# Ternary feed-forward: squares moved from GpSimd to ScalarE, rounding to VectorE, and column sums over pairs

### Which function is being tuned?

```python
def _ternary_linear(x, w):
    alpha = jnp.mean(jnp.abs(w))
    w_t = jnp.sign(w) * (jnp.abs(w) > 0.5 * alpha).astype(w.dtype)
    w_q = w + jax.lax.stop_gradient(w_t - w)
    d = x.shape[-1]
    rms = jnp.sqrt(jnp.sum(x * x, axis=-1, keepdims=True)) / jnp.sqrt(jnp.asarray(d, x.dtype))
    x_norm = x / (rms + EPS)
    return jnp.einsum('bsd,fd->bsf', x_norm, w_q)
h = jax.nn.gelu(_ternary_linear(x, w_up), approximate=False)
return _ternary_linear(h, w_down)
...
x = x + _L0_xattn_ref(_layernorm(x, axis=-1), ctx_768, ...)
x = x + _L0_ffn_ref(_layernorm(x, axis=-1), ...)
x = x + _L1_xattn_ref(_layernorm(x, axis=-1), ctx_768, ...)
x = x + _L1_ffn_ref(_layernorm(x, axis=-1), L1_ffn_w_up, L1_ffn_w_down)
```

### Which lines change?

The squares are made by ScalarE (activation Square) into hidden_sq, now four buffers. The rounding to act_hi is made by VectorE as a copy, ahead of its subtraction. VectorE adds the squares of two neighbouring units into one of two hidden_sq_sum buffers, one add per pair in place of three per chunk. TensorE sums the columns of each pair, 8 sets of four matmuls in place of 4; they write to the same PSUM columns, and the two pairs of a chunk accumulate there. GpSimd has no work left in the stage.

```diff
--- before.py
+++ after.py
@@ -187,7 +187,7 @@
         oT = yT
         x1.close()
         sb = sb_in(stack)
-        hsq = sb("hidden_sq", [P, 2, W])
+        hsq = sb("hidden_sq", [P, 4, W])
         hsum = sb("hidden_sq_sum", [P, 2, W])
 
         def unit(t):
@@ -467,20 +467,6 @@
             o1_low(NC - 2)
             o1_low(NC - 1)
 
-            for u in range(NC * KT):
-                pool.wait_ge(g_done, u + 1)
-                n, m = divmod(u, KT)
-                c = n * (KT - 1) + m - 1
-                if m == 0:
-                    if n >= 2:
-                        pool.wait_ge(ss_done, n - 1)
-                    o = hsum[:, n % 2, :]
-                else:
-                    if c >= 2:
-                        pool.wait_ge(gadd_done, c - 1)
-                    o = hsq[:, c % 2, :]
-                pool.tensor_tensor(o, act_f[:, u % 4, :], act_f[:, u % 4, :], ALU.mult).then_inc(gsq_done, 1)
-
 
         @block.scalar
         def _(act):
@@ -738,14 +724,13 @@
                 act.wait_ge(u_done, u + 1)
                 if u >= 4:
                     act.wait_ge(gl_done, u - 3)
-                    act.wait_ge(gsq_done, u - 3)
                 nc.scalar.activation(act_f[:, u % 4, :], ps[:, 4 + u % 2, :], ACT.Gelu).then_inc(g_done, 1)
 
-            def tern_high(u):
+            def tern_square(u):
                 act.wait_ge(g_done, u + 1)
                 if u >= 4:
-                    act.wait_ge(Y2_done, u - 3)
-                copy(act_hi[:, u % 4, :], act_f[:, u % 4, :]).then_inc(gh_done, 1)
+                    act.wait_ge(gadd_done, (u - 4) // 2 + 1)
+                nc.scalar.activation(hsq[:, u % 4, :], act_f[:, u % 4, :], ACT.Square).then_inc(gsq_done, 1)
 
             def tern_out(n):
                 act.wait_ge(Y2_done, KT * (n + 1))
@@ -753,14 +738,14 @@
 
             def tern_rms(n0, n1):
 
-                act.wait_ge(ss_done, n1)
+                act.wait_ge(ss_done, n1 * KT // 2)
                 i = slice(n0 * TC, n1 * TC)
                 nc.scalar.activation(row_std[:, i], ps[:, 0, i], ACT.Sqrt, scale=1.0 / FF).then_inc(std_done, 1)
 
             for u in range(NC * KT + 3):
                 if u < NC * KT:
                     gelu(u)
-                    tern_high(u)
+                    tern_square(u)
                 if u == NC * KT:
                     tern_rms(0, NC - 1)
                 if u >= 3 and (u - 3) % KT == KT - 1:
@@ -1048,21 +1033,27 @@
             ln_low(4)
 
 
-            def add_squares(u):
-                n, m = divmod(u, KT)
-                if m == 0:
-                    return
-                c = n * (KT - 1) + m - 1
-                dve.wait_ge(gsq_done, u + 1)
-                if m > 1:
-                    dve.wait_ge(gadd_done, c)
-                nc.vector.tensor_tensor(hsum[:, n % 2, :], hsum[:, n % 2, :], hsq[:, c % 2, :], ALU.add).then_inc(gadd_done, 1)
+            def tern_high(u):
+
+                dve.wait_ge(g_done, u + 1)
+                if u >= 4:
+                    dve.wait_ge(Y2_done, u - 3)
+                nc.vector.tensor_copy(act_hi[:, u % 4, :], act_f[:, u % 4, :]).then_inc(gh_done, 1)
+
+            def add_pair(v):
+
+                dve.wait_ge(gsq_done, 2 * v + 2)
+                if v >= 2:
+                    dve.wait_ge(ss_done, v - 1)
+                a, b = 2 * v % 4, (2 * v + 1) % 4
+                nc.vector.tensor_tensor(hsum[:, v % 2, :], hsq[:, a, :], hsq[:, b, :], ALU.add).then_inc(gadd_done, 1)
 
             for u in range(NC * KT + 1):
                 if u < NC * KT:
+                    tern_high(u)
                     low(gh_done, gl_done, u)
-                if u:
-                    add_squares(u - 1)
+                if u and u % 2 == 0:
+                    add_pair(u // 2 - 1)
             def tern_add(n0, n1):
 
                 dve.wait_ge(std_done, 1 if n0 == 0 else 2)
@@ -1447,14 +1438,15 @@
                 mm(o, w, chunk(xT_hi, n), start=True, stop=False)
                 mm(o, w, chunk(xT_lo, n), start=False, stop=True).then_inc(u_done, 1)
 
-            def sum_squares(n):
-
-                pe.wait_ge(gadd_done, (KT - 1) * (n + 1))
+            def sum_pair(v):
+
+                n = v // (KT // 2)
+                pe.wait_ge(gadd_done, v + 1)
                 if n == NC - 1:
                     pe.wait_ge(std_done, 1)
                 for k in range(TC):
-                    last = mm(ps[:, 0, n * TC + k:n * TC + k + 1], hsum[:, n % 2, k * P:(k + 1) * P], ones_col[:],
-                              start=n == 0 and k == 0, stop=True, skip_group_check=True)
+                    last = mm(ps[:, 0, n * TC + k:n * TC + k + 1], hsum[:, v % 2, k * P:(k + 1) * P], ones_col[:],
+                              start=v == 0 and k == 0, stop=True, skip_group_check=True)
                 last.then_inc(ss_done, 1)
 
             def down(u):
@@ -1473,8 +1465,8 @@
                     down(u - 2)
                 if u == 4:
                     pe.wait_ge(ln_lo, 4 * NC)
-                if u >= 4 and u % KT == KT - 1:
-                    sum_squares(u // KT - 1)
+                if u >= 4 and u % 2 == 0:
+                    sum_pair(u // 2 - 2)
                 if u >= 2 * KT and u % KT == 0:
                     turn_back(Y2_copied, u // KT - 2, u // KT - 1)
             turn_back(Y2_copied, NC - 1, NC)
```

### Where does the old version spend its time?

The page is one execution under the profiler, slowest core; times in us unless marked ns, Lnnn a source line. Parts: engine busy times, 40 slices in busy tenths (PEclk is TensorE's granted clock), DMA queues, the critical chain, the costliest instruction groups (busy, mean ns, idle before and its releaser), DMA issues.

```text
span 1268.2 us, 16191 instructions
## 1 busy us (share of the span) xinstructions
PE 1182.9 (93%) x5418; PEld 886.1 (70%) x5418; DVE 872.7 (69%) x1352; ACT 717.4 (57%) x892; POOL 285.9 (23%) x181
## 2 busy tenths in 40 slices
PE   2899999999999999999999999999997899789857
PEld 2677777777777777777777777777776566567635
DVE  6676766666777666667676666676766677757588
ACT  3455556566555565665555656655565444444664
POOL 5422221332111111221111112211111000355324
PEclk9899999999999999999999999999998999879976
DMA  5000000000000000000000000000000000000001
GB/s 163 19 19 19 3 9 0 0 0 0 0 0 0 0 0 0 0 0 0 0 0 0 0 0 0 0 0 1 1 1 1 1 1 1 1 1 1 1 0 34
DMA packets 9109, 8.73 MB, mean 7 GB/s; under 512 B 3026, under 2 KB 7828, under 8 KB 8980
## 3 DMA queue, kind: packets, MB, share of 16 engines
q1 hardware_dynamic: 4756, 6.40, 1.6%
q10 hardware_dynamic: 4320, 1.90, 0.6%
HBM read 7.25 MB, written 1.05 MB: 7 GB/s over the span
## 4 chain that ended last, share of the span: by engine, by line
PE 82%; DVE 10%; ACT 3%; issue 3%; DMA 1%; POOL 1%; ACTq 0%; DVEq 0%; POOLq 0%
PE ps L1090 21%; PE ps L1092 20%; PE ps L1091 20%; PE ps L1123 9%; PE ps L1361 3%; PE ps L1245 2%; PE ps L1376 2%; PE ps L1097 2%; DVE max_part L841 2%; PE ps L1130 1%; DMA x_tok<-in_x_dram 1%; DVE act_lo L973 1%; DVE hidden_sq_sum L1059 1%; PE ps L1299 1%; DVE x_centred L800 1%
## 5 line engine op out<-in xcount | busy, mean ns | idle before, releaser
L539 ACT ACTIVATE p_hi<-ps 128x1024 fp32r<-128x1024 f32 x256 | 263.1, 1028 | 348.7 <-PE ps L1092 348.7
L841 DVE TENSOR_REDUCE max_part<-ps 128x1 f32<-128x512 f32 x512 | 336.7, 684 | 82.0 <-PE ps L1123 81.6
L417 POOL TENSOR_TENSOR p_lo<-p_full,p_hi 128x1024 fp32r<-128x1024 f32 x64 | 152.1, 2400 | 715.5 <-ACT p_full L545 715.5
L545 ACT ACTIVATE p_full<-ps 128x1024 f32<-128x1024 f32 x256 | 260.9, 1019 | 0.0
L850 DVE TENSOR_TENSOR p_lo<-p_full,p_hi 128x1024 fp32r<-128x1024 f32 x192 | 241.4, 1257 | 27.3 <-ACT p_full L545 27.2
L1123 PE MATMUL ps<-ctxT_hi,q_hi 96*128 96x512 f32 x512 | 204.7, 410 | 6.5 <-DVE max_part L841 5.4
L1090 PE MATMUL ps<-p_hi,ctx_hi 128*97 128x512 f32 x512 | 205.4, 401 | 1.7 <-POOL p_lo L417 1.1
L1090 PE MATMUL ps<-q_hi,ctxT_hi 97*128 97x512 f32 x512 | 206.1, 403 | 0.5 <-ACT p_full L545 0.5
L1092 PE MATMUL ps<-q_hi,ctxT_lo 97*128 97x512 f32 x512 | 202.6, 396 | 0.0
L1092 PE MATMUL ps<-p_hi,ctx_lo 128*97 128x512 f32 x512 | 202.4, 395 | 0.0
L1091 PE MATMUL ps<-q_lo,ctxT_hi 97*128 97x512 f32 x512 | 202.0, 395 | 0.0
(11 more groups left out here) (239 smaller groups left out, 1345.4 us busy)
## 6 DMA issues: line engine op xcount, KB each, us to landing
weight_stage<-in_w_dram SPq DMA_DIRECT2D x3, 576.0 KB, 3.7
x_tok<-in_x_dram ACTq DMA_DIRECT2D x4, 256.0 KB, 12.1
out_dram<-x_tok SPq DMA_DIRECT2D x4, 256.0 KB, 2.3
ctxT<-in_ctxT_dram SPq DMA_DIRECT2D x1, 768.0 KB, 8.7
ctx_k<-in_ctx_dram ACTq DMA_DIRECT2D x1, 768.0 KB, 11.3
wq0T<-in_wq_dram SPq DMA_DIRECT2D x1, 512.0 KB, 3.6
wo<-in_wo_dram SPq DMA_DIRECT2D x1, 512.0 KB, 10.1
wk0T<-in_wk_dram SPq DMA_DIRECT2D x1, 384.0 KB, 4.9
```

The lines of the kernel that those rows point to most:

```text
L417: pool.tensor_tensor(p_lo[:, j % 4, :], p_f[:, j % 2, :], f32(p_hi[:, j % 4, :]), ALU.subtract).then_inc(pl_pool_done, 1)
L539: nc.scalar.activation(p_hi[:, j % 4, :], src, ACT.Exp, scale=SCORE0).then_inc(ph_done, 1)
L545: nc.scalar.activation(p_f[:, j % 2, :], src, ACT.Exp, scale=SCORE0).then_inc(pf_done, 1)
L841: nc.vector.reduce_max(mx_part[:, k // NC, k % NC:k % NC + 1], ps[:, max_bank(k, first), :], axis=AX).then_inc(mx_read, 1)
```

### How long did it take before?

| what | value |
|---|---|
| median of 3 runs | 1269.48 us (1269.29 to 1274.58) |
| span of the profiled execution | 1268.2 us |
| mean granted TensorE clock | 0.965 |
| PE (TensorE matmul) busy | 1182.9 us, 93% |
| DVE (VectorE) busy | 872.7 us, 69% |
| ACT (ScalarE) busy | 717.4 us, 57% |
| POOL (GpSimd) busy | 285.9 us, 23% |
| chain that ended last | PE 82%, DVE 10%, ACT 3%, issue 3% |

### What was expected?

The prediction took VectorE and GpSimd together to set the last stage's pace; 2.5 us from the pace and 2.7 us from the tail, less about 1 us given back, were netted as 4.5 us, giving 1265.0 us, range 1260.5 to 1270.0.

### Did it help?

The edit saved 0.61% of the run time.

The changed kernel takes 1263.44 us (median of 4 runs, 1262.09 to 1266.07) against 1270.86 us for the kernel before in the same comparison (4 runs, 1269.29 to 1274.58). The ratio is 0.9939, 95% interval 0.9923 to 0.9955: 0.61% faster, within 0.45 to 0.77%.

What follows compares the result with a forecast made beforehand.

Steps and rivals of the forecast that it cites:

- GpSimd's squares slow VectorE: Last stage: a VectorE subtraction takes 0.68 us with GpSimd idle, up to 1.52 us beside a GpSimd square; 21 us of squares go.
- The chances: Whole kernel: faster by over 0.5% 0.32, within 0.5% 0.58, slower by over 0.5% 0.10.
- the pace, 1.65 us per unit: Last stage, first to last Gelu: 1.82 us per unit falls to about 1.65, so the last Gelu comes 2.5 us earlier.
- three engines near 1.5 us per unit: Last stage: VectorE 1.5 us, ScalarE 1.4 us, TensorE about 1.5 us at full clock; coupled in order, about 1.65 us.
- TensorE at 1.5 us: Last stage, full clock: four matmuls 0.23 us apart and doubled column sums, 0.95 us a set, about 1.5 us per unit.
- VectorE at 1.5 us: Last stage, per unit: one subtraction (0.68), half an add (0.34) and one rounding copy (about 0.43) need 1.5 us.
- Rounding as a copy of 0.43 us: VectorE, last stage: 0.29 us for a 256-element copy, doubled without its fixed part, gives about 0.43 us.
- The tail, 2.7 us: After the last Gelu: VectorE's 5 us backlog shrinks to square, table load and root, about 2.3 us; another 2.7 us gained.
- About 1 us given back by TensorE's slower stretches: Last stage: slower TensorE stretches take back about 1 us of the gain.
- The way to a slower kernel that was named: Clock at half for most of the last stage: TensorE needs 2.8 us per unit, time about 1277 us; slower-by-over-0.5% chance 0.10.
- Square under Gelu's table: ScalarE, last stage: Square shares Gelu's table, which no row shows; otherwise thirty-two loads would add 41 us, held unlikely.
- The sums over pairs: Last stage: counted as half an add (0.34 us) per unit on VectorE and twice the column sums on TensorE.

### Why was the prediction right, and where a term was off?

**The main cause.** The kernel became 0.61% faster (1263.44 us against 1270.86, interval 0.45 to 0.77%) because GpSimd no longer runs in the last stage, where it and VectorE had taken turns. With the squares alone put back on GpSimd the changed kernel took 1275.75 us, 12.3 us more. With sixteen products on GpSimd that nothing reads or waits for, it took 1275.23 us, 11.8 us more, and 1273.68 us when unused matmuls also kept TensorE's clock at 1.00. Both cost more than the whole gain, since VectorE now has the rounding as well. VectorE's subtraction of 128x512 takes 0.69 us with GpSimd idle and 1.52 us in turns with it. The Trainium skill, "SBUF — State Buffer", section "Who interferes with whom", says that a VectorE instruction with two SBUF inputs contends with a GpSimd instruction that reads SBUF, and that a copy in a 2-port mode contends with GpSimd too: whichever comes first keeps the shared port pair for the whole instruction, and the other blocks. The trace agrees in direction for both kinds: the cast went from 0.42 to 1.26 us. The turns are shorter than the lengths would make them one after the other: 1.29 us from the start of a slowed cast to the next start, against 0.42 + 1.04 = 1.46 us, and 1.44 us for an add or a subtraction, against 0.69 + 1.04 = 1.73 us. So part of the two lengths still overlaps; which part, no run shows.

**GpSimd's squares slow VectorE: right.** The prediction said that VectorE and GpSimd set the pace together and that VectorE's slow instructions would go with the squares, which it read from VectorE's durations and the squares beside them. The subtraction's mean went from 1053 to 692 ns, and came back to 1051 ns with the squares put back.

**Forecast of 1265.0 us, measured 1263.44: right in direction and range, too small in size.** The forecast gain was 4.5 us on 1269.48 (its terms, 2.5 us from the pace and 2.7 us from the tail less 1 us given back, add up to 4.2); measured was 0.61% of 1270.86, which is 7.8 us (5.7 to 9.8). The chances leaned to a change within 0.5%, and it was above that.

**The term that was mis-sized: the pace, 1.65 us per unit.** The last Gelu was to come 2.5 us earlier relative to the first; it came 6.2 us earlier, at 1.40 us per unit (21.0 us over 15 steps). The forecast took three engines near 1.5 us per unit and added 0.15 us for their being coupled. Two things were missed, of about the same size. First, the start: the first five Gelus began 1.15 us apart, as fast as ScalarE gets through a Gelu and a square, because the buffers were free and TensorE had no column sums yet; over those four steps that is 2.0 us less than at 1.65 us. Second, the coupling: the other eleven steps took 16.4 us, 1.49 us each and not 1.65, which is 1.8 us less. There one engine sets the pace, TensorE, with 1.47 us per unit in the steady stretch, and nothing comes on top. TensorE at 1.5 us was thus right, though by luck in part: its four matmuls and half a set of column sums make 1.4 us, and the turning back of the outputs, which was not counted, makes the rest. VectorE at 1.5 us was too high, since lengths were added as if each instruction began when the last had ended. The trace of the kernel before already had the right measure, in a place where GpSimd was idle:

```profile
1232.66 0.68 DVE L1059 TENSOR_TENSOR hidden_sq_sum<-hidden_sq_sum,hidden_sq 128x512 f32<-128x512 f32 x1
1233.26 0.68 DVE L973 TENSOR_TENSOR act_lo<-act_full,act_hi 128x512 fp32r<-128x512 f32 x1
```

They start 0.60 us apart at a length of 0.68. The changed kernel's VectorE loop over two units takes 2.73 us, 1.36 per unit; it is near the limit and not the limit.

**Rounding as a copy of 0.43 us: right.** It measured 0.42 us. The Trainium skill, "VectorE: DVE Perf Modes", section "Mode 2×_2P — use both read ports for one tensor", says that a single-input f32 copy runs at two elements per cycle and a two-input operation does not; the trace agrees, with 0.42 against 0.69 us for the same 128x512.

**The tail, 2.7 us: right.** VectorE was to have no backlog left, so that the final additions wait only for the last square, a table load and a root, 2.3 us behind the last Gelu. It measured 2.2 us from that Gelu's end, through these steps. The last Gelu's start to the start of the final additions went from 5.6 to 2.8 us, and to the end of the last addition from 10.7 to 8.0 us. Part of this is not GpSimd's: with the sums over pairs alone, in the kernel before, the latter was already 9.2 us, and with the sums per chunk in the changed kernel it was 8.9 us.

**About 1 us given back by TensorE's slower stretches: wrong.** The changed kernel's clock was 1.00 from 1230 to 1255 us, so of its eight sets of column sums only the last, in the tail, met a lower clock. The way to a slower kernel that was named, TensorE at half clock for most of the stage, did not come about either. That the clock stayed up is not the main cause of the gain: with TensorE filled with unused matmuls, the kernel before kept 1.00 too (1230 to 1262 us) and still took 1269.25 us against 1270.47, a ratio of 0.9982 (0.9964 to 1.0000). What a fall of the clock would cost the changed kernel, in which TensorE sets the pace, was not measured.

**Square under Gelu's table: right.** That each square might need a table load of its own, 41 us in all, was held unlikely. ScalarE made ten table loads over the whole kernel before and ten after.

**The sums over pairs** were priced as part of VectorE's load, with no gain of their own. Alone in the kernel before, they gave 0.19% (1268.20 against 1271.41 us). Taken out of the changed kernel, they left 1263.24 us, no difference that can be measured: they take four adds from VectorE and give TensorE four sets of column sums, and these two engines are about 0.1 us per unit apart.

**What stays open.** The parts depend on each other, and not all combinations were run. With the sums over pairs and the squares on GpSimd, rounding on VectorE was costly: 1.0052 of the time before, against 0.9981 with rounding left on ScalarE. The kernel before with GpSimd's squares taken away and nothing else changed was not run, so how much of its own time the turns cost is known only from the changed kernel. Rounding left on ScalarE together with the squares there was not tried either.

### What carries over to other kernels?

When one VectorE instruction shows two durations for one shape, look at what GpSimd does in the same microseconds: work there that looks free, even work that nobody waits for, can cost VectorE most of its length. Here each turn cost VectorE 0.84 us for 1.04 us of GpSimd work, and sixteen unused products cost the kernel 11.8 us. Read an engine's load from the starts of its instructions in an undisturbed stretch, not from the sum of their lengths. Where several engines have nearly equal loads, look for the one whose load is largest over a whole period, here four units with the turning back of the outputs; in this stage no coupling came on top. Before crediting a gain to a clock that stayed up, fill the gaps of the old kernel and see whether the time follows.

### What did the runs show of the hardware that was not expected?

- A VectorE cast with a single SBUF input waits for GpSimd as the two-input subtraction does: 0.42 us alone, 1.26 us in turns. The expectations had counted only two-input instructions.
- GpSimd pays as well: the product of 128x512 took 1.04 us alone and 1.49 us in turns, and both engines together completed one instruction each per 1.44 us.
- TensorE's granted clock fell from 1.00 to 0.50 in the kernel before, between 1236 and 1238 us. TensorE had been busy 1.19 us of the 2 us before that and 1.11 us of these 2 us. The clock stayed at 0.50 until past 1246 us, though TensorE was busy throughout from 1240 us. With fewer gaps, when unused matmuls were put into TensorE's waits, it stayed at 1.00 from 1230 to 1262 us. The gaps do not settle it alone: in the kernel before with sums over pairs TensorE was busy only 4.51 of the 7 us up to 1237 (4.77 in the kernel before), and its clock did not fall there.
